# An expert layer with its routed tokens sorted by expert in DRAM

## The diff under test

The layer is replaced by one in two halves of 16 tiles of 128 tokens. Within a half, all tiles are normalised, turned and routed, each token is given two slots in a DRAM buffer sorted by expert, with each expert's share rounded up to whole blocks of 128, and 32 indirect DMAs scatter the normalised tokens there. A half has 48 blocks (the number is fixed), computed as 24 pairs with the expert of each block read into a register. A unit is a shared tile (both shared experts, 512 columns of gate and up) or a pair of routed blocks; the order is 16 tiles and 24 pairs of the first half, then 16 tiles and 24 pairs of the second. The results of the pairs are stored to DRAM sorted and gathered back with 64 indirect DMAs in all; VectorE weighs them, adds the shared result, normalises and adds to X. The first half's rows are combined between units 47 and 58, the second's after the last unit. The weights are laid out by expert. The scatter and gather semaphores of both expert layers move to the core.

```diff
-        self.sorted_x = [nc.dram_tensor(f"sorted_x{h}", ((NT + 7) * P, DIM), F32, kind="Internal").ap() for h in range(2)]
+        self.sorted_x = [nc.dram_tensor(f"sorted_x{h}", ((NT + 16) * P, DIM), F32, kind="Internal").ap() for h in range(2)]
+        self.scattered, self.gathered = ({layer: [ctx.enter_context(nc.semaphore(f"{layer}_{n}{i}")) for i in range(2)] for layer in ("moe0", "moe1")}
+                                         for n in ("scattered", "gathered"))
...
-def fused_moe_layer(core, router_dram, wg_dram, wu_dram, wd_dram, spread_dram):
...
+def sorted_moe_layer(core, router_dram, wgu_dram, wd_dram, shared_dram, shared_down_dram):
 
...
+    E, _, H2 = wgu_dram.shape
+    H = H2 // 2
+    S2 = shared_dram.shape[1]
+    S = S2 // 2
+    SC = S // P
+    HALVES, PICKS, PAIR = 2, 2, 2
+    TILES = NT // HALVES
+    ROWS = BATCH // HALVES
+    BLOCKS = PICKS * TILES + E
+    PAIRS = BLOCKS // PAIR
+    ALL = HALVES * PAIRS
+    UNITS = HALVES * (TILES + PAIRS)
+    RING = 4
+    SUBS = 2
+    AT_NORMAL, AT_TURN, AT_LOGITS, AT_EXPS = (1, 3), (4, 8, 12, 16), (17, 18, 19, 20), 22
+    AT_COUNTS = (1, 26)
+    AT_ROUTE = ((0, 0, 0, 2, 3), (21, 23, 24, 27, 28))
+    AT_COMBINE, PIECES = 47, 3
...
+        def tile_of(n):
+            h, i = n // (TILES + PAIRS), n % (TILES + PAIRS)
+            return TILES * h + i if i < TILES else None
+
+        def pair_of(n):
+            h, i = n // (TILES + PAIRS), n % (TILES + PAIRS)
+            return PAIRS * h + i - TILES if i >= TILES else None
+
...
+            def load(r):
+                if r % PAIRS == 0:
+                    sp.wait_ge(scattered[r // PAIRS], 16 * PICKS * TILES)
+                wait_from(sp, block_turned, r - RING + 1)
+                sp.dma_start(xs[:, r % RING, :, :], rows_of(sorted_x, r)).then_inc(block_loaded[r % RING], 16)
+
...
+            def scatter(h):
+                pool.wait_ge(slots_ready, h + 1)
+                pool.wait_ge(xn_ready, ROWS * (h + 1))
+                for t in range(TILES):
+                    for i in range(PICKS):
+                        pool.indirect_dma_start(sorted_x[h], bass.IndirectOffsetOnAxis(ap=sloti[:, h, i, t:t + 1], axis=0),
+                                                xn[:, h, t, :], None).then_inc(scattered[h], 16)
+
+            def gather(u):
+                h = u // ROWS
+                if u % ROWS == 0:
+                    for i in range(RING):
+                        pool.wait_ge(block_stored[i], 16 * len(range(i, PAIRS * (h + 1), RING)))
+                wait_from(pool, got_free, u - 1)
+                for j in range(TPB):
+                    for i in range(PICKS):
+                        t = u % ROWS * TPB + j
+                        pool.indirect_dma_start(got[:, u % 2, j, i, :], None, sorted_y[h],
+                                                bass.IndirectOffsetOnAxis(ap=sloti[:, h, i, t:t + 1], axis=0)).then_inc(gathered[u % 2], 16)
+
...
+            def expert_of(r, i):
+                n = PAIR * (r % PAIRS) + i
+                return bass.ds(pe.value_load(own[0:1, r // PAIRS, n:n + 1], min_val=0, max_val=E - 1), 1)
+
...
+            def turn_block(r):
+                pe.wait_ge(block_loaded[r % RING], 16 * (r // RING + 1))
+                if r == 0:
+                    pe.wait_ge(shifted, 1)
+                wait_from(pe, block_copied, r)
+                for i in range(PAIR):
+                    for k in range(KC):
+                        at_col = (i * KC + k) * P
+                        last = pe.transpose(px[:, at_col:at_col + P], xs[:, r % RING, i, k * P:(k + 1) * P], core.ident[:, :])
+                last.then_inc(block_turned, 1)
+
+            def up(n):
+                wait_from(pe, h_made, n - 1)
+                if tile_of(n) is not None:
+                    t = tile_of(n)
+                    g, j = t // TPB % ROWS, t % TPB
+                    pe.wait_ge(xT_ready, t // TPB + 1)
+                    for k in range(KC):
+                        last = pe.matmul(ph[:, n % 2, :], xT[:, g, k, j * P:(j + 1) * P], ws[:, k, :], start=k == 0, stop=k == KC - 1)
                 else:
...
+                    r = pair_of(n)
+                    if r % PAIRS == 0:
+                        pe.wait_ge(slots_ready, r // PAIRS + 1)
+                    pe.wait_ge(block_copied, r + 1)
+                    for i in range(PAIR):
+                        e = expert_of(r, i)
                         for k in range(KC):
...
+            for n in range(UNITS):
+                if n + 1 < UNITS and pair_of(n + 1) is not None:
+                    if pair_of(n + 1) == 0:
+                        pe.wait_ge(w_loaded, 16 * (KC + 1))
+                    turn_block(pair_of(n + 1))
+                up(n)
+                if n > 0:
+                    turn_hidden(n - 1)
+                if n > 1:
+                    down(n - 2)
+                if n in AT_TURN:
+                    turn_input(ROWS + AT_TURN.index(n))
+                if n in AT_LOGITS:
+                    logits(ROWS + AT_LOGITS.index(n))
+                if n in AT_COUNTS:
+                    counts(AT_COUNTS.index(n))
+            turn_hidden(UNITS - 1)
+            down(UNITS - 2)
+            down(UNITS - 1)
 
...
+            def bend(n):
+                act.wait_ge(up_ready, n + 1)
+                wait_from(act, h_made, n - 1)
+                if tile_of(n) is not None:
+                    done = act.activation(sg[:, n % 2, :], ph[:, n % 2, 0:S], ACT.Silu)
+                else:
+                    done = act.activation(sg[:, n % 2, 0:PAIR * H].rearrange("p (i h) -> p i h", i=PAIR),
+                                          ph[:, n % 2, 0:PAIR * H2].rearrange("p (i h) -> p i h", i=PAIR)[:, :, 0:H], ACT.Silu)
+                done.then_inc(bent, 1)
+
+            def copy_hidden(n):
+                act.wait_ge(h_turned, n + 1)
+                wait_from(act, y_ready, n - 1)
+                high = P if tile_of(n) is not None else H
+                act.activation(hT[0:high, n % 2, :, :], pg[0:high, 0:SC * P].rearrange("p (c n) -> p c n", c=SC), ACT.Copy).then_inc(h_ready, 1)
+
+            def take(n):
+                act.wait_ge(y_ready, n + 1)
+                if tile_of(n) is not None:
+                    t = tile_of(n)
+                    if t == TILES:
+                        act.wait_ge(scattered[0], 16 * PICKS * TILES)
+                    to = ysh[:, t, :] if t < TILES else xn[:, 0, t - TILES, :]
+                    act.activation(to, py[:, n % 2, 0:DIM], ACT.Copy).then_inc(y_copied, 1)
+                else:
+                    r = pair_of(n)
+                    wait_from(act, block_stored[r % RING], 16 * (r // RING))
+                    act.activation(ys[:, r % RING, :, :], py[:, n % 2, :].rearrange("p (i d) -> p i d", i=PAIR), ACT.Copy).then_inc(y_copied, 1)
+
...
+            def store(n):
+                if pair_of(n) is not None:
+                    r = pair_of(n)
+                    act.wait_ge(y_copied, n + 1)
+                    act.dma_start(rows_of(sorted_y, r), ys[:, r % RING, :, :]).then_inc(block_stored[r % RING], 16)
...
+            for n in range(UNITS):
+                if n + 1 < UNITS and pair_of(n + 1) is not None:
+                    copy_block(pair_of(n + 1))
+                if n > 2:
+                    store(n - 3)
+                bend(n)
+                if n > 0:
+                    copy_hidden(n - 1)
+                if n > 1:
+                    take(n - 2)
...
+            def multiply(n):
+                dve.wait_ge(bent, n + 1)
+                wait_from(dve, h_turned, n - 1)
+                if tile_of(n) is not None:
+                    done = dve.tensor_tensor(hs[:, n % 2, :], sg[:, n % 2, :], ph[:, n % 2, S:S2], ALU.mult)
+                else:
+                    by_block = lambda ap, w: ap[:, n % 2, 0:PAIR * w].rearrange("p (i h) -> p i h", i=PAIR)
+                    done = dve.tensor_tensor(by_block(hs, H), by_block(sg, H), by_block(ph, H2)[:, :, H:H2], ALU.mult)
+                done.then_inc(h_made, 1)
+
...
+            def combine(u, piece):
+                h, g = u // ROWS, u % ROWS
+                mix = ysh[:, TPB * g:TPB * (g + 1), :] if h == 0 else xn[:, 0, TPB * g:TPB * (g + 1), :]
+                if piece == 0:
+                    dve.wait_ge(gathered[u % 2], 16 * TPB * PICKS * (u // 2 + 1))
+                    if g == 0:
+                        dve.wait_ge(y_copied, unit_of(PAIRS * h))
+                    for i in range(PICKS):
+                        for j in range(TPB):
+                            last = dve.scalar_tensor_tensor(out=mix[:, j, :], in0=got[:, u % 2, j, i, :], scalar=share[:, h, i, TPB * g + j:TPB * g + j + 1],
+                                                            in1=mix[:, j, :], op0=ALU.mult, op1=ALU.add)
+                            chain.mark(last)
+                        chain.wait()
+                    dve.sem_inc(got_free, 1)
+                elif piece == 1:
```

(194 more changed lines are left out.)

182 lines of the change are left out of this document (126 added, 56 removed).

## The program it belongs to

```python
x = x + layernorm(ffn(layernorm(x)))

def ffn(x):                      # x: 4096 x 256
    out = shared experts: sum over n of (silu(x @ wg_s[n]) * (x @ wu_s[n])) @ wd_s[n]
    probs = softmax(x @ router_w)              # 16 experts
    weights, indices = top_k(probs, 2)
    weights = weights / (weights.sum(-1) + 1e-9)
    comb = sum(one_hot(indices, 16) * weights[..., None], axis=1)
    h = silu(x @ wg_r[e]) * (x @ wu_r[e])      # every e, 64 units
    h = h * comb[:, e]
    return out + sum over e of h @ wd_r[e]
```

## Where the time went without the edit

| | |
|---|---|
| time, median of 3 runs (lowest, highest) | 6654.17 us (6653.45, 6660.53) |
| profiled execution: time, span | 6656.93 us, 6655.1 us |
| TensorE busy (PE) | 4641.9 us (70%) |
| VectorE busy (DVE) | 4707.7 us (71%) |
| ScalarE busy (ACT) | 2813.3 us (42%) |
| GpSimd busy (POOL) | 2754.2 us (41%) |
| mean granted TensorE clock | 0.85 of full |

### One profiled run, no edit

How to read it: one execution, slowest core, us unless ns; L and a number is a source line. 1 busy time by engine, 2 the same in 40 slices (tenths; PEclk the granted TensorE clock), 3 DMA queues, 4 the chain that set the end, 5 groups by cost and what they waited for, 6 DMA issues and landing times. The chain is left out here.

```text
span 6655.1 us, 67422 instructions
## 1 busy us (share of the span) xinstructions
PE 4641.9 (70%) x20004; PEld 2377.4 (36%) x20004; DVE 4707.7 (71%) x10618; ACT 2813.3 (42%) x5449; POOL 2754.2 (41%) x1955
## 2 busy tenths in 40 slices
PE   4301001989996888986789888379578888478884
PEld 2200001554553333332233333246334433344443
DVE  6699997554344999997699999622377665645556
ACT  3222221111113666663666665244134444177780
POOL 0389986000002888876688787213221110000000
PEclk7655555999998999999899999689778898699996
DMA  0100000000001444443244444313222221054430
GB/s 30 62 0 0 1 0 15 0 20 6 0 0 36 137 143 139 144 138 127 96 145 149 143 147 147 119 59 113 78 80 82 61 69 34 22 79 71 71 49 32
DMA packets 252879, 473.11 MB, mean 71 GB/s; under 512 B 33215, under 2 KB 166782, under 8 KB 252286
## 3 DMA queue, kind: packets, MB, share of 16 engines
q1 hardware_dynamic: 246398, 452.28, 23.2%
q0 software_dynamic: 6144, 16.79, 0.8%
HBM read 408.02 MB, written 60.95 MB: 70 GB/s over the span
## 5 line engine op out<-in xcount | busy, mean ns | idle before, releaser
L1567 POOL TENSOR_TENSOR bw_G<-bw_G,bw_Cs 128x1024 f32<-128x1024 f32 x256 | 611.1, 2391 | 193.7 <-DVE bw_G L1636 192.3
L1567 POOL TENSOR_TENSOR fw_G<-fw_G,fw_Cs 128x1024 f32<-128x1024 f32 x256 | 610.8, 2389 | 193.7 <-DVE fw_G L1636 192.2
L1636 DVE TENSOR_TENSOR_SCAN bw_G<-bw_dA,bw_B 128x1024 f32<-128x1024 f32 x256 | 584.8, 2284 | 32.1 <-ACT bw_dA L1419 6.6
L1636 DVE TENSOR_TENSOR_SCAN fw_G<-fw_dA,fw_B 128x1024 f32<-128x1024 f32 x256 | 584.8, 2284 | 31.0 <-ACT fw_dA L1419 5.1
L1271 PE MATMUL bw_py<-bw_G,ident 128*128 128x512 f32 x1024 | 493.3, 605 | 6.8 <-POOL bw_G L1567 5.5
L1271 PE MATMUL fw_py<-fw_G,ident 128*128 128x512 f32 x1024 | 491.5, 603 | 6.4 <-POOL fw_G L1567 5.1
L2976 DVE CUSTOM_DVE_ANT_0 causal_prob<-causal_far,causal_pscore 128x384 f32<-128x384 f32 (+3 forms) x512 | 243.6, 486 | 276.4 <-PE causal_pscore L2739 274.9
L478 PE MATMUL scan_pk<-ident,qkv 64*128 64x64 f32 x384 | 51.9, 317 | 542.8 <-ACT scan_kqv L506 509.8
L1419 ACT ACTIVATE fw_dA<-fw_delta,fw_A 128x511 f32<-128x511 f32 x512 | 335.0, 716 | 155.7 <-DVE fw_G L1636 155.1
L1419 ACT ACTIVATE bw_dA<-bw_delta,bw_A 128x511 f32<-128x511 f32 x512 | 334.9, 717 | 152.4 <-DVE bw_G L1636 151.7
L523 ACT ACTIVATE scan_seen<-scan_states 128x1024 f32<-128x1024 f32 x128 | 131.1, 1024 | 617.4 <-DVE scan_states L635 470.6
(11 more groups left out here) (483 smaller groups left out, 11424.5 us busy)
## 6 DMA issues: line engine op xcount, KB each, us to landing
fw_Cs<-c_rows SPq DMA_DIRECT2D x256, 512.0 KB, 3.7
bw_Cs<-c_rows SPq DMA_DIRECT2D x256, 512.0 KB, 3.7
lsh_stack<-lsh_query_parts SPq DMA_DIRECT2D x256, 128.0 KB, 3.1
causal_stack<-qk_parts SPq DMA_DIRECT2D x256, 128.0 KB, 6.9
lsh_others<-lsh_angles SPq DMA_DIRECT2D x64, 256.0 KB, 3.9
qk_parts<-causal_parts SPq DMA_DIRECT2D x24, 512.0 KB, 4.1
sorted_x<-scan_blank SPq DMA_DIRECT2D x2, 4992.0 KB, 24.0
moe_xs<-sorted_x SPq DMA_DIRECT2D x78, 128.0 KB, 2.2
```

The costliest lines, as they stand in the source:

```text
L1567: pool.tensor_tensor(G[:, s % REUSE, :, :], G[:, s % REUSE, :, :], Cs[:, s % RING, :, :], ALU.mult).then_inc(hc_ready, 1)
L1636: dve.tensor_tensor_scan(flat(G[:, s % REUSE, :, :]), flat(dA[:, s % RING, :, :]), flat(B[:, s % 2, :, :]), 0.0, ALU.mult, ALU.add).then_i ...
```

## Timing with the edit

The kernel now needs 2.3% less time.

| | before | after |
|---|---|---|
| time, median (lowest, highest) | 6656.23 us (6653.45, 6660.53) | 6506.28 us (6499.61, 6512.72) |
| ratio to before, 95% interval | | 0.9774 (0.9757 to 0.9791) |
| profiled execution: span | 6655.1 us | 6501.9 us |
| the layer, from its first VectorE row to the next layer's | 1487.5 to 2071.3, 583.7 us | 1485.4 to 1921.7, 436.3 us |

The change takes 150 us off the time. By the two traces the layer accounts for 147.5 us of it. What lies ahead of it takes 1485.4 us for 1487.5, and what lies behind it 6501.9 - 1921.7 = 4580.2 us for 6655.1 - 2071.3 = 4583.8.

What follows compares the result with a forecast made beforehand. The prediction took TensorE to bound the layer and summed 336 + 45 + 60 + 25 = 466 us against 595, 129 us less; it forecast 6522 us, range 6460 to 6600 us.

Steps and rivals of the forecast that it cites:

- What is removed: Routed work of the TensorE-bound layer: 96 blocks of 128 tokens were to replace 512.
- What is put in their place: TensorE work after the change: 32 shared tiles at 3.3 us and 48 pairs at 4.8 us, 336 us.
- Inside a pair: TensorE per pair: eight up passes (0.2 us each), four 256-column passes, six transposes (0.18 us each), four reads; about 4.8 us.
- The price of a read: Reading an expert's number holds TensorE's weight loads up by 44.3/156 = 0.28 us.
- The strongest way to the other side: Five handoffs bind units, TensorE at half clock: 80 units of 7 us plus 130 us, 6750 us in all; slower 0.08.
- The start: Before units flow: norm, logits and choice of the first half add about 45 us on the path.
- The tail: At the layer's end, TensorE idle while last rows are gathered, weighed and normalised: about 60 us.
- The scatter: Scatters of the normalised tokens should hide behind the shared tiles; no time in the sum.
- The rest: Turning and routing the second half, and combines that delay VectorE's products, add about 25 us.

## Looking back

### Why the prediction was right, and which of its terms were off

The change makes the kernel 150 us faster, 6506 us for 6656, because 64 routed blocks, which kept TensorE busy for about 444 us, became 48 pairs, which take about 211. The forecast was 6522 us (3 us under its own sum), 16 us above what was measured. Its argument, to price the layer by what keeps TensorE and add the start and the tail, held for the layer as a whole. That it came so close is in part luck. The layer was put at 466 us and lasts 436, but the layer before was put at 595 us and lasts 584 by its own rows, so 11 of the 30 us cancelled. Most terms were too large, one wait was missing, and inside a pair two errors offset each other.

- **What is removed.** The prediction took the layer before to be bound by TensorE. That is shown: leaving two of its ten blocks out made the kernel before 98 us faster (85 to 111), 6.1 us for each of the 16 removed blocks (6.5 us by its trace), and TensorE stayed 98% busy. By the trace of the kernel before a block takes 6.94 us (the 80 blocks last from 1506.7 to 2062 us), so the 64 routed blocks were about 444 us of the layer's 584. At 6.1 to 6.5 us they would be 390 to 416.
- **What is put in their place.** The 48 pairs take 4.40 us each in the second half's stretch, 211 us if all went so; the prediction said 4.8. A shared tile takes 2.80 us at the full clock (its up products start at 1537.02, 1539.82 and 1542.62 us), where 3.3 was said. Together 211 + 32 x 2.8 = 301 us instead of 336. These two are the terms that were mis-sized most.
- **Inside a pair.** The prediction added four reads of an expert's number (1.1 us) to the passes (3.7 us). With constant experts a pair takes 2.76 us, which is its passes alone; the reads add the other 1.64 us. So the passes were priced 0.9 us too high and the reads 0.5 us too low. Nor do the two simply add: with the reads in place eight more passes cost 0.08 us a pair, without them 0.89. The short up passes were put at the 0.2 us of a weight load, and eight of them take 0.89 us, 0.11 each. The 0.18 us for a transpose came from no row; six of them take 0.81 us, 0.14 each. Both are read from start to start in the rows of a pair with constant experts:

```profile
1749.53 0.66 PE L1071 MATMUL moe_px<-ident,moe_xs 128*128 128x128 f32 x4
1750.02 1.06 PE L1090 MATMUL moe_ph<-moe_wgu,moe_xsT 128*128 128x128 f32 x8
1750.91 0.38 PE L1098 MATMUL moe_pg<-ident,moe_hs 128*64 128x128 f32 x2
1751.23 1.13 PE L1110 MATMUL moe_py<-moe_wd,moe_hT 64*128 64x256 f32 x4
1752.29 0.66 PE L1071 MATMUL moe_px<-ident,moe_xs 128*128 128x128 f32 x4
```

- **The price of a read.** It was put at 0.28 us, from the other sorted expert layer's rows, 54 us over 192 reads. With constant experts the kernel was 57 us faster (give or take 15; 69 us by the layer in the trace), and with one number read per half and kept it took the same time as with constant experts. So the price in the sum was about right, rather low, and that is luck. The 44.3 us behind it are idle time of the weight loads over 156 products, while that layer reads one number for these products of each block, 78 in all. TensorE itself waited there for only 2.0 us, and in the layer before the change, which reads no numbers, the weight loads stood idle just as well, for 77.1/320 = 0.24 us each. Both rows are of the kernel before:

```profile
L1872 PE MATMUL moe_ph<-moe_w,moe_xsT 128*128 x312 | 156.9, 628 | 2.0 <-issue 1.5 <-ACT moe_xsT L1929 0.5
...
L975 PEld LDWEIGHTS moe_pgu<-moe_xT,moe_wu 128*128 128x128 f32 x320 | 61.0, 191 | 77.1 <-issue 77.1
```

- **Reads and the clock.** The reads also bring the clock down: it is 0.82 on average among the pairs, and 1.00 with constant experts. That costs little. Of 19 pairs in a row after the change (1768.50 to 1851.74 us), the 12 wholly at 1.00 take 4.32 us on average, with TensorE idle for 1.00 us; the other 7, at 0.56 to 0.71, take 4.49 us, with 0.08 us idle. The longer passes fill time in which TensorE would have waited. Over all 19 the pace is 4.38 us, 0.06 us above that of the pairs at 1.00, so of the 1.64 us that the reads add, nearly all is there at the upper clock. With the up products issued twice and the reads in place a pair took 4.48 us, and TensorE's idle time shrank instead. One pair of each kind after the change, each from the copy of one result to the next:

```profile
1812.88:1817.52 4.64, 3.41 (x19) 2.18 (x20) 0.29 (x1) 1.77 (x4) 0.00 (x0) 1.00 0.42 113
1817.52:1821.88 4.36, 4.36 (x19) 3.42 (x20) 0.29 (x1) 1.85 (x4) 0.00 (x0) 0.61 0.43 120
```

Here is a pair after the change as TensorE saw it (start, duration, and the idle time before it in brackets): the down products of two blocks, each behind a wait, then come the transposes, the up products of two blocks with a shorter wait between them, the turned hidden units, and the next down products behind a wait of 0.86 us.

```profile
1797.39 0.69 PE L1110 MATMUL moe_py<-moe_wd,moe_hT 64*128 x2 [0.21 <-issue]
1798.77 0.69 PE L1110 MATMUL moe_py<-moe_wd,moe_hT 64*128 x2 [0.68 <-issue]
1799.39 0.66 PE L1071 MATMUL moe_px<-ident,moe_xs 128*128 128x128 f32 x4
1799.88 0.61 PE L1090 MATMUL moe_ph<-moe_wgu,moe_xsT 128*128 x4
1800.68 0.71 PE L1090 MATMUL moe_ph<-moe_wgu,moe_xsT 128*128 x4 [0.18 <-issue]
1801.22 0.38 PE L1098 MATMUL moe_pg<-ident,moe_hs 128*64 128x128 f32 x2
1802.46 1.46 PE L1110 MATMUL moe_py<-moe_wd,moe_hT 64*128 x4 [0.86 <-issue]
```

- **The strongest way to the other side** was that the handoffs and not TensorE would bind the units, at half the clock. Handoffs do not: with constant experts TensorE is busy for 57.5 of 59 us, and eight more passes per pair then cost 0.89 us a pair and 35 us in all. In the changed kernel the reads set the pairs' pace. The lowered clock did come, in part, with the reads and not with the handoffs, and it cost hardly any time.
- **The start** was put at 45 us and takes 33 us (from the last addition of the layer before at 1482.6 to the first shared tile at 1515.4).
- **The tail** was put at 60 us and lasts 59 us, from TensorE's end at about 1860 to the last addition to X at 1919. It lies wholly on the path: without the second half's gathers and combine the layer is 54.6 us shorter by the trace and the kernel 49 us faster.
- **The scatter** was said to hide behind the shared tiles. It does not quite: TensorE waits 12.8 us for the first block. It was in no term of the sum. GpSimd issues the 32 scatters of a half one after the other, from 1534.9 to 1575.3 us, the first block's load follows at 1576.8, and the shared tiles in front end at 1566.9.
- **The rest**, put at 25 us for turning and routing the second half and for the combines, is what is left of the layer's 436 us after 301, 33, 59 and 13: 30 us. It was not tried by itself. In the trace TensorE waits for VectorE's products for 7.6 us of it, between 1696 and 1765 us, where the combines of the first half run.

So of the 444 us of routed blocks, about 211 come back as pairs, in which the price of the reads, 57 to 69 us, is contained, 51 us as a longer tail (59 for 8 us), 12 us as a longer start (33 for 21), 13 us as the wait for the scatter and 30 us in the rest. The shared experts cost 21 us less than the 111 of their 16 blocks. That leaves 444 - 211 - 51 - 12 - 13 - 30 + 21 = 148 us, the 147.5 that the layer lost.

### What to carry to other kernels

When a dense layer is bound by one engine, price the sparse form by that engine's passes in the rows, then add what the sparse form cannot overlap: the start until the first unit, and the tail behind the last one, which here were 92 us of 436. Look also at what stands between the passes: reading four numbers per unit was worth about 60 us here, and with them in place eight more passes per pair cost next to nothing. A mean granted clock below 1 is not yet a cost. Before putting lost time down to it, compare the units that ran wholly at the upper clock with the others: here they took 4.32 and 4.49 us.

### What the runs showed of the hardware

Eight more up passes in every pair left the pace almost unchanged (4.48 for 4.40 us), and the granted clock went from 0.82 on average, a mix of the two levels of 1.2 and 2.4 GHz, to the upper one throughout. TensorE was idle for 11.6 of 87.37 us in the one case and for 9.5 in the other. The clock did not set the pace: after the change the pairs wholly at the upper level took 4.32 us on average, and those at 0.56 to 0.71 took 4.49. In the tail, where TensorE did nothing, the clock was 0.50. The Trainium skill says in "TensorE: Matmul & The Clock Gate" (section "What's actually happening") that the default state is the throttled one and that activity releases it; the 0.50 in the tail and the 1.00 with more products agree.

Reading a number that an engine needs for its next operand's address cost 57/192 = 0.30 to 69/192 = 0.36 us a read on the path, the address arithmetic included, and in the pair shown above the gaps before the down products reached 0.86 us. The Trainium skill names about 600 ns as the floor of a tensor load in "DMA: Bandwidth & Descriptors" (section "Latency and other measured facts"). No row here shows how long a read takes by itself, only the idle time that it leaves on TensorE. If the four reads of a pair follow one another and nothing else holds it, a read with its arithmetic takes at most 4.32/4 = 1.1 us, an estimate from the pairs at the upper clock that no run has tried.
